# Feed-forward weight rows loaded from GpSimd's DMA queue during the attention

**Profiler page.** One profiled execution on the slowest core, in us unless ns is written; L12 is line 12 of the kernel. 1 busy time (PEld: TensorE's weight loads), 2 busy tenths in 40 slices (PEclk: granted clock), 3 DMA queues, 4 the chain that ended last, 5 costly groups with the idle time before them and its releaser, 6 DMA issues.

```text
span 888.7 us, 17657 instructions; the slowest of 8 cores (872.5 to 888.7 us)
## 1 busy us (share of the span) xinstructions
PE 815.6 (92%) x6208; PEld 406.1 (46%) x6208; DVE 370.9 (42%) x484; ACT 443.1 (50%) x556; POOL 188.2 (21%) x203
## 2 busy tenths in 40 slices
PE   2778789888998799999999999999999999999998
PEld 2344445444554355555444444444444444444443
DVE  5687776885777466666698100000100001000000
ACT  3568879988999699899533002430023300233000
POOL 2665345333336111111100411001110011100100
PEclk9998989999998799999999999999999999999999
DMA  8818998799567997877886321001210012100101
GB/s 255 262 25 193 239 202 271 214 207 243 180 185 171 183 281 204 244 245 227 212 248 190 119 95 48 0 1 48 95 48 1 1 48 95 47 1 1 48 24 48
DMA packets 65443, 121.10 MB, mean 136 GB/s; under 512 B 33616, under 2 KB 34128, under 8 KB 65360
## 3 DMA queue, kind: packets, MB, share of 16 engines
q1 hardware_dynamic: 62256, 112.74, 46.0%
q0 software_dynamic: 2528, 6.88, 3.4%
q10 hardware_dynamic: 576, 0.35, 0.2%
HBM read 100.10 MB, written 14.68 MB: 129 GB/s over the span
## 4 chain that ended last, share of the span: by engine, by line
PE 73%; ACT 7%; issue 6%; DMA 5%; DVE 5%; SPq 2%; POOL 1%; ACTq 0%; DVEq 0%; POOLq 0%
PE ps L694 25%; PE pw L717 12%; PE pav L717 12%; PE ps L641 6%; ACT attnT L980 5%; PE pw L615 5%; PE pav L661 5%; PE pw L588 3%; DMA Wqb<-Wout 2%; SPq L1108 1%; DMA xr_sb<-x 1%; PE pw L600 1%; DVE bst L793 1%; ACT rs L972 1%; PE pav L710 1%
## 5 line engine op out<-in xcount | busy, mean ns | idle before, releaser
L980 ACT ACTIVATE attnT<-ps,negC 128x1024 bf16<-128x1024 f32 (+1 forms) x320 | 305.5, 1012 | 32.4 <-PE ps L641 31.4
L1009 ACT ACTIVATE h_sb<-ps,cfp 128x512 bf16<-128x512 f32 x128 | 87.9, 687 | 301.1 <-PE ps L694 301.1
L694 PE MATMUL ps<-xnT,W1q 128*128 128x512 bf16 x1024 | 221.7, 379 | 0.0
L694 PEld LDWEIGHTS ps<-xnT,W1q 128*128 128x128 fp8e4 x1024 | 100.1, 98 | 120.6
L641 PE MATMUL ps<-QO,khsT 64*128 64x512 bf16 (+3 forms) x640 | 117.8, 362 | 23.5 <-ACT attnT L980 15.2
L1058 POOL TENSOR_TENSOR attnT<-attnT,od_mask 128x256 bf16<-128x256 bf16 x128 | 93.7, 742 | 200.4 <-ACT attnT L980 198.4
L661 PEld LDWEIGHTS pav<-vones,attnT 128*128 128x128 bf16 x2176 | 102.5, 100 | 72.4 <-issue 30.5
L661 PE MATMUL pav<-vones,attnT 128*128 128x65 bf16 x2176 | 118.2, 197 | 8.2 <-DVE o_sb L890 5.0
L911 DVE TENSOR_TENSOR stg<-pav,stg 128x512 f32<-128x512 f32 x16 | 11.0, 691 | 267.7 <-PE pav L717 259.7
L1067 POOL TENSOR_TENSOR stg<-stg,b_sb 128x1024 f32<-128x1024 f32 x16 | 37.4, 2342 | 373.3 <-DMA stg<-ypart 269.7
L717 PE MATMUL pw<-W2q,h_sb 128*128 128x512 fp8e4 x512 | 112.1, 379 | 0.0
(11 more groups left out here) (96 smaller groups left out, 444.3 us busy)
## 6 DMA issues: line engine op xcount, KB each, us to landing
stg<-W1T SPq DMA_DIRECT2D x64, 512.0 KB, 6.0
stg<-W2T SPq DMA_DIRECT2D x64, 512.0 KB, 5.0
y<-stg SPq DMA_DIRECT2D x15, 512.0 KB, 2.9
xw<-x SPq DMA_DIRECT2D x24, 256.0 KB, 6.9
ypart<-xw SPq DMA_DIRECT2D x24, 256.0 KB, 5.8
stg<-ypart SPq DMA_DIRECT2D x12, 512.0 KB, 4.4
xr_sb<-x SPq DMA_DIRECT2D x8, 512.0 KB, 11.4
wq<-Wq SPq DMA_DIRECT2D x8, 512.0 KB, 13.1
```

What stands on the lines that cost most here:

```text
L694: mm = pe.matmul(ps[:, k % 4, :], W1q[:, c, fc * 128:(fc + 1) * 128], xnT[:, c, g * BW:(g + 1) * BW], start=(c == 0), stop=(c == ND - 1))
L980: ac.activation(attnT[:, st % 6, :, j0:512], ps[:, 2 * (st % 2):2 * (st % 2) + 2, 0:512 - j0], AF.Exp, bias=negC[:, 0:1]).then_inc(s_exp, 1)
L1009: ac.activation(h_sb[:, fc, :], ps[:, k % 4, :], AF.Relu, bias=b1_sb[:, fc:fc + 1]).then_inc(s_h, 1)
```

**Old kernel.**

- median of three runs: 887.87 us
- profiled execution, its own time: 890.34 us
- its span on the slowest core (core 1): 888.7 us
- spans of the eight cores: 872.5 to 888.7 us
- TensorE busy: 815.6 us (92%)
- ScalarE busy: 443.1 us (50%)
- VectorE busy: 370.9 us (42%)
- GpSimd busy: 188.2 us (21%)

**Computes.**

```python
def _quantize(W):
    gamma = jnp.mean(jnp.abs(W))
    return jnp.clip(jnp.round(W / (gamma + EPS)), -1.0, 1.0)
...
xn = _layernorm(x, axis=-1)
# attention: 16 heads of 64, one shared key and value head, 2 null keys,
# q and k l2-normed, scale 8, causal with a free prefix of 64
attn = jax.nn.softmax(sim, axis=-1)
...
h = jax.nn.relu(jnp.einsum('bsd,fd->bsf', xn, Wq1) + b1)   # d_ff = 4096
ffn = jnp.einsum('bsf,df->bsd', h, Wq2) + b2
x = x + attention(xn) + ffn
```

**Modification.** The loads of the 103 jobs in the table (rows 4 to 106) are issued by GpSimd, behind the mask of their step, and signal semaphores of their own (`s_stp`). The first four rows and the last 21 stay with SP.

```diff
--- before.py
+++ after.py
@@ -435,6 +435,7 @@
     s_oT = [sem(f"s_oT{k}") for k in range(4)]
 
     s_stg = [sem(f"s_stg{k}") for k in range(4)]
+    s_stp = [sem(f"s_stp{k}") for k in range(4)]
     s_wfree = sem("s_wfree")
     s_ta = sem("s_ta")
     s_gcol = sem("s_gcol")
@@ -455,6 +456,17 @@
     s_y = sem("s_y")
     s_yst = [sem(f"s_yst{k}") for k in range(4)]
     s_ylast = sem("s_ylast")
+
+    def wsrc(u):
+        t = u % 64
+        return W1r[t // 8][t % 8] if t < 32 else W2r[t - 32]
+
+    def wait_w(eng, u):
+
+        if 4 <= u < NJA + 4:
+            eng.wait_ge(s_stp[u % 4], 16 * (u // 4))
+        else:
+            eng.wait_ge(s_stg[u % 4], 16 * len([n for n in range(u % 4, u + 1, 4) if n < 4 or n >= NJA + 4]))
 
     def bank(key):
         if key in WBANK:
@@ -745,7 +757,7 @@
             u = njob[0]
             njob[0] += 1
             slot = u % 4
-            ve.wait_ge(s_stg[slot], 16 * (u // 4 + 1))
+            wait_w(ve, u)
             if u < 64:
                 ve.reduce_sum(pabs[:, u:u + 1], stg[:, slot, :], axis=AX.X,
                               apply_absolute_value=True).then_inc(s_wfree, 1)
@@ -1043,6 +1055,15 @@
                 gp.wait_ge(s_um, NU)
                 gp.dma_start(out=Wqb[:, 2 * k:2 * k + 2, :], in_=Woutr[:, 2 * k:2 * k + 2, :]).then_inc(s_wout, 16)
 
+        nload = [4]
+
+        def load():
+
+            u = nload[0]
+            nload[0] += 1
+            gp.wait_ge(s_wfree, u - 3)
+            gp.dma_start(out=stg[:, u % 4, :], in_=wsrc(u)).then_inc(s_stp[u % 4], 16)
+
         for s in PREL:
             stage(s)
         gp.wait_ge(s_od, 16)
@@ -1057,6 +1078,9 @@
                 gp.wait_ge(s_exp, st + 1)
                 gp.tensor_tensor(a, a, mask[:, kind, :].unsqueeze(1).broadcast_to([128, 2, 128]),
                                  ALU.mult).then_inc(s_mask, 1)
+            for s in SCHED[st]:
+                if s[0] == "job":
+                    load()
 
 
         gp.wait_ge(s_av, NB * NP)
@@ -1091,15 +1115,11 @@
                 return
             if u >= 4:
                 sy.wait_ge(s_wfree, u - 3)
-            t = u % 64
-            src = W1r[t // 8][t % 8] if t < 32 else W2r[t - 32]
-            sy.dma_start(out=stg[:, u % 4, :], in_=src).then_inc(s_stg[u % 4], 16)
+            sy.dma_start(out=stg[:, u % 4, :], in_=wsrc(u)).then_inc(s_stg[u % 4], 16)
 
         def stage(s):
             kind = s[0]
-            if kind == "job":
-                load()
-            elif kind == "ln3":
+            if kind == "ln3":
                 B, k = s[1], s[2]
                 i = 4 * B + k
                 if B == 0:
@@ -1139,7 +1159,8 @@
                         sy.dma_start_transpose(QO[:, :, i * 128:(i + 1) * 128], o_sb[:, k, :]).then_inc(s_oT[k], 16)
 
 
-        for _ in range(NJ - NJA):
+        nload[0] = NJA + 4
+        for _ in range(NJ - NJA - 4):
             load()
         sy.wait_ge(s_wfree, NJ)
         for i in range(4):
```

**Forecast.** The prediction took TensorE and ScalarE together to bound the attention, not the weight loads. From 888 us it took 4 us gained and added 3 us lost, giving 887 us, range 877 to 901.

**Effect.** The edit cost 3.8% of the run time.

The changed kernel takes 924.77 us in the median of its runs, against 888.55 us for the kernel before in the same comparison. The ratio is 1.0377, with a 95% interval of 1.0331 to 1.0422: slower by 3.8%. The profiled execution took 912.4 us, with a span of 910.9 us on its slowest core (core 0).

A forecast was written before the change was run, and what follows sets the result against it.

The forecast's parts named there:

- TensorE and ScalarE together set the pace in the attention: Attention, 120 to 240 us: TensorE busy 104.14 and ScalarE 108.51 of 120 us; the weight loads don't set the pace.
- SP no longer holds a load behind a transpose, which brings 4 us: SP's queue: of VectorE's 12.0 us of row waits 8.7 are in reach; half, 4 us, counted as reaching TensorE.
- GpSimd's order costs about 3 us: GpSimd in the attention: 61 us more issue work; TensorE's 3.3 us wait for squares doubles, about 3 us lost.
- A row from GpSimd's queue lands in 6.9 us, four jobs ahead, so its landing stays hidden: Weight rows on GpSimd's queue: landing takes 6.9 us, 10.0 at worst, wanted four jobs later, so it should stay hidden.
- The way to a slower end that was named: GpSimd, held by VectorE's jobs and own issues, delivers masks and squares late: 908 us; slower by over 2% given 0.13.

**Why the prediction was wrong.**

The forecast was 887 us (877 to 901), within 2% of before. The kernel measured slower by 3.8% (924.77 us against 888.55).

The main cause: the order of SP's queue had kept the weight rows behind the transposes of the attention output, and the change took that order away. Rows of 512 KB then move beside the transposes; these land later (median 8.6 us for 4.9), VectorE may not overwrite `o_sb` (20.6 us of waits for 0.7), and TensorE waits for VectorE (19.6 us for 5.0, on the slowest cores) at the start of blocks 1, 2 and 3, the later three of the four blocks of 512 queries. With only the 16 loads around those transposes on GpSimd, and the other 112 on SP, the kernel took 1.0243 times the time of before; with those 16 back on SP and the other 87 on GpSimd it took 1.0088. What GpSimd's own order costs by itself is 0.9% (below). On two cores the squares and masks, which GpSimd makes for TensorE, outweigh the transposes: TensorE waited 6.5 and 7.1 us for `o_sb` on cores 5 and 7, and 15.3 and 17.2 us for squares and masks.

- "TensorE and ScalarE together set the pace in the attention": this held as an average, over windows of 120 and 140 us. It was no reason to leave the block starts out, where one chain (transpose landed, VectorE writes `o_sb`, TensorE's next values) had almost no slack: VectorE already waited 0.7 us for a transpose in the profiled execution, and a transpose had taken 16.5 us to land. The waits by group and the landing times showed both beforehand.
- "SP no longer holds a load behind a transpose, which brings 4 us": this is the step that failed. The hold was taken for pure loss, the 12.0 us that VectorE waited for landed rows, and the sum has no term for what the freed rows do to the transposes. The hold was a priority, and the transposes lived on it. Nor did the gain come: VectorE's waits for rows went from 12.0 to 10.1 us on the slowest core and rose from 8.9 to 15.2 us on average over the eight, and with the rows around the transposes back on SP the ratio still wasn't below 1. The Trainium skill ("DMA: Bandwidth & Descriptors", section "Queues, rings and completion order") states that each DMA engine takes turns, packet by packet, between the queues that have work for it. The traces agree in effect, though none shows the turns: 16 rows from GpSimd's queue or from ScalarE's stretched the transposes' median landing from 4.9 to 7.2 and 6.4 us, and 103 loads of 2 KB hardly did (5.3 us).
- "GpSimd's order costs about 3 us": mis-sized. With all rows on SP and only 2 KB loads in their place on GpSimd the kernel took 1.0093 times the time of before, some 8 us. On that run's slowest core TensorE waited 5.8 us for squares and 4.5 us for masks, where the kernel before had 0.6 and 1.4 on the same core. The forecast let the squares cost 3 us and left the masks out.
- "A row from GpSimd's queue lands in 6.9 us, four jobs ahead, so its landing stays hidden": the typical landing held, with a median of 6.1 us, but the longest took 16.2 us, not 10.0, and not every landing was hidden. On cores 5 and 7 VectorE waited 21.8 and 24.8 us for rows, where it had waited 8.5 and 6.9.
- The way to a slower end that was named, masks and squares late by a third of 61 us, gave 908 us; that mechanism is there but worth 0.9% when no row moves beside the transposes. Most of the time came by another way, and no rival named it.
- TensorE's busy time rose too, 359.79 to 364.88 us for the same 4097 matmuls of the attention, at a mean granted clock of 0.94 for 0.96. In the stretch from the first transpose's issue to the next write of `o_sb` at the start of block 1 the clock was 1.00 of the 2.4 GHz level before and 0.83 after, with TensorE busy 8.70 of 9.90 us before and 9.86 of 15.20 after. By core its busy time over the whole kernel rose by 3.4 to 12.9 us (four cores, those whose matmul records are complete in both profiles). No run set the clock apart from the waits, so what share it has by itself stays open.

**What to carry to other kernels.**

A queue in order is also a priority: before a transfer is moved out of it "so that it holds nothing up", list what it stood behind, and whose landing a buffer's reuse waits for. Take the slack of that reuse from the waits (here VectorE already waited 0.7 us once, so there was next to none) and from the landing times, not from the busy shares of a window of 100 us. If large loads must leave the queue, let those near a transfer with a deadline stay behind it: putting 16 of 103 back recovered three quarters of this loss.

**What the runs showed of the hardware.**

- A second queue disturbs alike whether the profile calls it software (GpSimd's, q0) or hardware (ScalarE's, q10): with the same 16 rows on GpSimd's queue VectorE waited 10.9 to 28.9 us for the transposes, by core, and on ScalarE's 10.1 to 22.1 us. The Trainium skill ("DMA: Bandwidth & Descriptors", section "Issuing engines are not separate DMA queues") states that transfers started by ScalarE, SyncE or GpSimd run on the same 16 DMA engines and interleave. The traces agree: rows from either of the two other queues slowed SP's transposes, by the waits above.
- Transposes hold the engine that issues them, and longer when other loads move. Four of them took SP 5.32 us to issue at the start of block 1 before and 8.11 after. With only the 16 rows on GpSimd's queue it was 30.88 us in the worst stretch seen, at the start of block 3, where four of these rows were issued beside them and the last load of the output weights 5.4 us ahead.
- At the start of block 3 the four transposes were slow already before the change: issuing them took 18.20 us, and VectorE still didn't have to wait for `o_sb` there. GpSimd's queue was loading the output weights, four times 512 KB, issued from 275.8 to 284.6 us, and TensorE waited for them until 303.5 us. No run moved these loads, so that they are the cause is not shown.
- VectorE's own work grew when GpSimd issued the 103 loads: its busy time went from 370.9 to 381.1 us with the change, and to 379.4 us with 2 KB loads in place of the rows, but only to 371.5 us with 16 rows (each on the slowest core). What makes it longer, and how much of it reached TensorE, no run shows.
